# An attention kernel with a relative bias: the bias constants in steps of 64 queries, multiplied on the query side by VectorE

## The chip, the cores and the metric

The kernel runs on all 8 cores of one Trainium2 chip (trn2). Each core computes one sequence of the batch by itself, without talking to the others. The metric is the device time of the slowest core in microseconds (us); the time of a kernel is the median of its runs.

## What is computed

One transformer block on x of 8 x 512 x 128 in float32: layer norm, attention with 16 heads of 8 channels and a learned relative bias, a residual, then layer norm, a gated feed-forward part and a residual. Cut to the attention scores, around which the change is made:

```python
q, k, v = proj(wq, bq), proj(wk, bk), proj(wv, bv)      # 16 heads of 8
scores = einsum('bhqd,bhkd->bhqk', q, k) / sqrt(8)
n = query - key
bucket = n where n < 16, else 16 + int(log(n / 16) / log(128 / 16) * 16), at most 31; 0 for n < 0
attn = softmax(scores + rel_bias[bucket], axis=-1)      # rel_bias: 32 buckets x 16 heads
```

So the bias of a score hangs on the distance alone. It is one constant for keys behind the query (bucket 0), another one for all distances from 113 up (bucket 31), and runs through the buckets between.

## The kernel before

The heads go in 8 pairs. Scores are needed twice. First, 64 score tiles of 128 queries by 512 keys (two heads by four query blocks in a pair) give the row maxima: PE multiplies `q_stack` and `k_stack` into `ps_max` (max_scores, L582), and VectorE adds the bias from `bias_tab` and takes the maximum in one instruction (maximum, L1043), followed by a read of its accumulator into `maxes`, which the compiler adds as an instruction of its own. Second, 32 units of one key block of 128 keys by 512 queries for both heads give the exponentials: PE computes the scores again, transposed, into `ps_exp` (exp_scores, L635), adds the bias to them (L642), and ScalarE takes the exponential (L849). PE then multiplies these with the values (p_v, L670).

To keep precision, q and k are split into three bfloat16 parts, which are stacked with the products that count as 48 rows of a head; a pair fills 96 rows of the stacks. The rows behind them, from 96 on, carry what is added in exp_scores: two rows with the row maxima (SHIFT_ROW; -1 on the key side, the maximum's two parts on the query side), and then the rows of the constant part of the bias. That part is a step function: for key block j of 128 keys and all queries before the block (query below 128 j) the score has the bias of bucket 0 less that of bucket 31, a constant of the head, in three bfloat16 parts. That takes 3 blocks by 3 parts by 2 heads, 18 rows, so a stack has 116 rows (EXP_ROWS). On the query side these rows hold masks of ones, loaded once from `qconst` (L492). On the key side ScalarE multiplies masks from `bc_bits` with the constants in `k_scale`, one instruction for each pair (L928), at the first of the pair's eight ticks.

What the steps leave is the band near the diagonal, added by four more matmuls for each key block and head, one for each 32 keys (a chunk): a selection matrix times `band_tab`. A chunk's band starts at the block's first query and is 144, 176, 208 or 240 columns wide (128 at most in the last key block, where the queries end).

The constants themselves come early: PE multiplies a one-hot table with `rel_bias` (L711), ScalarE copies the result (L911), and POOL splits it into parts (L1220 to L1225) in the order in which its queue has it, ahead of the copies into `bias_tab` (L1231).

The order of the work is written out by hand. Each engine runs through the same list of ticks (`for t in range(TICKS)`). In tick t below 64, PE issues tile t and VectorE takes its maximum; in the same tick PE issues half of an exponential unit, from tick 11 on, and in odd ticks a step of p_v. `ps_max` has two buffers, so PE's tile n waits for the maximum of tile n-2. When a pair's eight maxima are there, POOL splits them into parts (split_shift, L1244), PE transposes them, and they go into rows 96 and 97 of `q_stack`: by ScalarE for the first two pairs (place_shift), by VectorE for the last (L1113), and for the others by ScalarE's copy_shift (L832) and a DMA that SP issues (load_shift, L466). On SP the loads of the pair after next stand in the same queue.

Of the kernel before, what the change touches and what calls it, by code (L numbers as in the profile page):

```python
# [39 lines left out]
CONSTS = PARTS * (NB - 1)  # L40
# [3 lines left out]
EXP_ROWS = CONST_ROW + 2 * CONSTS  # L44
# [50 lines left out]
BC_KEYS = BC_IDENT + P  # L95
BC_COLS = BC_KEYS + LEN
# [65 lines left out]
def float_constants():  # L162
    table = np.zeros((P, FC_COLS), np.float32)
    table[:, FC_IDENT:FC_IDENT + P] = np.eye(P)
    table[:, FC_MASK + 2] = -1.0
    for a in range(2):
        for row, _, part in const_rows(a):
            table[row, FC_MASK:FC_MASK + 3] = float(part >= 1), float(part == 2), 0.0
    return table


def bit_constants():
# [5 lines left out]
    for a in range(2):  # L178
        for row, j, _ in const_rows(a):
            bits[row, BC_KEYS + j * P:BC_KEYS + (j + 1) * P] = BF16_ONE  # L180
    bits[SHIFT_ROW:CONST_ROW, BC_KEYS:BC_KEYS + LEN] = BF16_ONE
# [3 lines left out]
def query_constants():  # L185

    bits = np.zeros((2 * CONSTS, 2, LEN), np.uint16)
    for a in range(2):
        for row, j, _ in const_rows(a):
            bits[row - CONST_ROW, a, :j * P] = BF16_ONE  # L190
    return bits
# [16 lines left out]
def attention_ffn_program(nc, x, weights, wo_rows, columns, bo_row, rel_bias, onehot, fconst, bconst, qconst,  # L208
                          select_bits, y):
    ctx = ExitStack()  # L210
    with ctx:
# [39 lines left out]
        k_const = sb("k_const", [P, PAIRS])  # L251
        k_const_part = sb("k_const_part", [P, PAIRS], BF16)
        k_const_less = sb("k_const_less", [P, PAIRS])
        k_scale = sb("k_scale", [P, PAIRS])
# [1060 lines left out]
```

## Time and profile before

| | us |
|---|---|
| median of three runs | 93.80 |
| lowest and highest of them | 93.72, 95.03 |
| the profiled execution, whole | 93.17 |
| its span on the slowest core (core 7), from the first instruction to the last | 91.4 |
| spans of the eight cores | 89.8 to 91.4 |

The profile shows the slowest core of one execution. Its times count from the start of the span. PE is TensorE's matmuls, PEld its weight loads, DVE VectorE, ACT ScalarE, POOL GpSimd, SP the queue that issues DMAs. A row of the timeline gives start, duration, engine, line, operation and output <- inputs; in square brackets the idle time of the engine ahead of it. Groups give the total busy time and the mean of one instruction in ns. The stretch of the 64 tiles runs from 15.86 to 65.53 us: tile t of the list is number t mod 8 of pair t div 8.

### The profile page before, as it was taken

Reading aid. Unit: us, or ns where it says so; the run is one execution under the profiler, and the core shown is the slowest. Engines: PE = TensorE matmul, PEld = TensorE weight load, DVE = VectorE, ACT = ScalarE, POOL = GpSimd, SP = SyncE. Lnnn points to the kernel's source line nnn. Section 1 sums busy time; section 2 is a strip of 40 time slices with the busy share of each in tenths; the row PEclk is TensorE's granted clock in tenths of the full one; section 3 lists DMA queues with packets and bytes.
Section 4 is the critical chain, followed back from the end, with each engine's and each line's share of the span. In section 5 each row is a group of like instructions: output and inputs, shape, how many; then the busy total and the mean of one; then the engine's idle time right before and its main releaser. Section 6 shows DMA issues by size and latency. Waiting matters only on the chain.

```text
span 91.4 us, 3015 instructions; the slowest of 8 cores (89.8 to 91.4 us)
## 1 busy us (share of the span) xinstructions
PE 83.2 (91%) x1224; PEld 47.9 (52%) x1224; DVE 69.7 (76%) x212; ACT 59.1 (65%) x92; POOL 28.6 (31%) x60
## 2 busy tenths in 40 slices
PE   5989899999999899999998999998999999999900
PEld 2233644445635334487534676444684798647800
DVE  4488098998599998989999989999656309884640
ACT  0476492466859998479895598976769940098500
POOL 7998968991071010045013110105100500000000
PEclk9999999999999999999999999999999999999999
DMA  2950855883699879540351460100100000000011
GB/s 52 188 116 10 79 153 121 56 171 78 51 157 318 164 166 227 91 81 22 89 46 27 91 45 8 25 11 5 25 11 0 7 0 0 0 0 0 7 57 61
DMA packets 8957, 6.44 MB, mean 70 GB/s; under 512 B 2829, under 2 KB 8846, under 8 KB 8942
## 3 DMA queue, kind: packets, MB, share of 16 engines
q1 hardware_dynamic: 8606, 6.03, 36.0%
q10 hardware_dynamic: 336, 0.20, 0.7%
q8 instruction: 10, 0.16, 0.7%
q14 instruction: 5, 0.04, 0.2%
HBM read 4.60 MB, written 1.48 MB: 67 GB/s over the span
## 4 chain that ended last, share of the span: by engine, by line
PE 58%; DVE 26%; DMA 4%; ACT 3%; issue 3%; POOL 0%; DVEq 0%; SPq 0%
DVE ps_max L1043 16%; PE ps_max L582 11%; PE ps_out L670 9%; PE ps_exp L635 8%; DMA rb_sb<-rel_bias 4%; PE ps_exp L642 3%; PE ps_max L543 3%; PE ps_exp L559 3%; ACT probs L849 2%; PE ps_max L809 2%; DVE maxes L1043 2%; PE ps_misc L670 2%; PE ps_out L762 2%; PE ps_max L679 2%; PE ps_exp L553 2%
## 5 line engine op out<-in xcount | busy, mean ns | idle before, releaser
L1043 DVE CUSTOM_DVE_ANT_0 ps_max<-ps_max,bias_tab 128x512 f32<-128x512 f32 x64 | 42.8, 712 | 3.3 <-PE ps_max L582 2.2
L849 ACT ACTIVATE probs<-ps_exp 128x1024 f32<-128x1024 f32 x32 | 32.5, 1024 | 9.5 <-PE ps_exp L642 9.2
L582 PE MATMUL ps_max<-k_stack,q_stack 96*32 96x512 bf16 x256 | 27.4, 384 | 1.3 <-DVE maxes L1043 1.0
L635 PE MATMUL ps_exp<-q_stack,k_stack 116*32 116x512 bf16 x256 | 26.7, 381 | 0.3 <-ACT probs L849 0.3
L642 PE MATMUL ps_exp<-band_tab,bc_bits 96*32 96x128 bf16 (+4 forms) x256 | 19.5, 240 | 0.0
L670 PE MATMUL ps_out<-probs,v_sb 128*32 128x256 f32 (+1 forms) x200 | 18.5, 404 | 0.0
L582 PEld LDWEIGHTS ps_max<-k_stack,q_stack 96*32 96x32 bf16 x256 | 7.7, 93 | 13.8 <-DVE maxes L1043 8.8
L642 PEld LDWEIGHTS ps_exp<-band_tab,bc_bits 96*32 96x32 bf16 x256 | 9.5, 97 | 3.4
L635 PEld LDWEIGHTS ps_exp<-q_stack,k_stack 116*32 116x32 bf16 x256 | 9.3, 95 | 3.5 <-ACT probs L849 1.3
L1244 POOL CAST shift_parts<-maxes 128x8 bf16<-128x8 f32 x8 | 1.5, 189 | 26.7 <-issue 16.1
L1043 DVE DVE_READ_ACCUMULATOR2_ANT maxes<- 128x1 f32 x64 | 9.0, 141 | 0.0
L670 PEld LDWEIGHTS ps_out<-probs,v_sb 128*32 128x32 f32 x200 | 7.1, 110 | 1.7
L1262 POOL TENSOR_TENSOR o_t<-o_t,inverse_wide 128x512 f32<-128x512 f32 x3 | 3.8, 1280 | 11.8 <-DVE inverse_wide L1064 11.8
L543 PE MATMUL ps_max<-warm 128*64 128x512 bf16 x14 | 6.4, 634 | 0.9 <-DVE warm L1069 0.9
L856 ACT ACTIVATE log_variance<-moments,eps_col 128x2 f32<-128x2 f32 x4 | 1.2, 297 | 7.4 <-DVE moments L994 7.2
L928 ACT ACTIVATE k_stack<-bc_bits,k_scale 20x512 bf16<-20x512 bf16 x8 | 5.6, 716 | 0.2
L1231 POOL COPY bias_tab<-near_bias 128x768 bf16<-128x768 bf16 x6 | 5.0, 873 | 0.0
L559 PE MATMUL ps_exp<-parts,sel_bits 128*32 128x128 bf16 (+2 forms) x54 | 4.2, 308 | 0.0
L543 PEld LDWEIGHTS ps_max<-warm 128*64 128x64 bf16 x14 | 2.1, 167 | 3.5 <-issue 2.5
L905 ACT ACTIVATE q_stack<-ps_exp 96x384 bf16<-96x384 f32 (+1 forms) x4 | 2.2, 540 | 2.1 <-PE ps_exp L559 2.1
L1052 DVE STREAM_TRANSPOSE sums_t<-ps_misc 128x256 f32<-128x256 f32 x1 | 0.5, 450 | 3.7 <-PE ps_misc L670 3.7
L1064 DVE STREAM_TRANSPOSE inverse_wide<-inverse_t 128x512 f32<-128x512 f32 (+1 forms) x5 | 3.0, 592 | 0.1
(143 smaller groups left out, 114.3 us busy)
## 6 DMA issues: line engine op xcount, KB each, us to landing
bias_tab<-bias_line_dram SPq DMA_DIRECT2D x8, 128.0 KB, 5.2
k_stack<-k_image SPq DMA_DIRECT2D x6, 96.0 KB, 3.2
q_stack<-q_image SPq DMA_DIRECT2D x12, 48.0 KB, 2.0
band_tab<-band_line_dram SPq DMA_DIRECT2D x3, 180.0 KB, 5.0
q_stack<-qconst SPq DMA_DIRECT2D x2, 144.0 KB
w_sb<-weights SPq DMA_DIRECT2D x2, 128.0 KB, 3.3
y<-y_sb SPq DMA_DIRECT2D x2, 128.0 KB, 2.2
k_image<-parts SPq DMA_DIRECT2D x1, 192.0 KB, 5.0
```

What stands on the lines that cost most here:

```text
L543: pe.matmul(bank[0:P // 2, :], warm[:, :], warm[:, :].unsqueeze(1).broadcast_to([P, 2 * LEN // P, P // 2]), start=True, stop=True)
L559: mm = pe.matmul(bank[c * CHUNK:(c + 1) * CHUNK, cols], selection(SEL_Q + ((part * FIRST_PAIRS + p) * 2 + a) * MAX_ROWS, c), parts[:, 0, p ...
L582: mm = pe.matmul(ps_max[n % 2][c * CHUNK:(c + 1) * CHUNK, :], q_stack[0:MAX_ROWS, 2 * p + a, first:first + CHUNK], k_stack[0:MAX_ROWS, p, ...
L635: pe.matmul(ps_exp[e % 2][c * CHUNK:(c + 1) * CHUNK, a, :], k_stack[0:EXP_ROWS, p, first:first + CHUNK], q_stack[0:EXP_ROWS, 2 * p + a, :] ...
L642: mm = pe.matmul(ps_exp[e % 2][c * CHUNK:(c + 1) * CHUNK, a, kb * P:kb * P + width], bits(slice(0, PARTS * CHUNK), BC_CHUNK, CHUNK), band, ...
L670: mm = pe.matmul(bank[32 * j:32 * j + 32, first:end], v_sb[:, kb, GH * g + j, :], probs[g % 2][:, j // 2, j % 2, kb, first:end], start=kb ...
L849: nc.scalar.activation(probs[g % 2][:, p % 2, :, kb, :], ps_exp[e % 2][:, :, :], ACT.Exp).then_inc(exped, 1)
L928: nc.scalar.activation(k_stack[MAX_ROWS:EXP_ROWS, p, :], bits(slice(MAX_ROWS, EXP_ROWS), BC_KEYS, LEN), ACT.Copy, scale=k_scale[MAX_ROWS:E ...
L1043: nc.vector.tensor_tensor_reduce(ps_max[n % 2][:, :], ps_max[n % 2][:, :], window, 1.0, -3.0e38, ALU.add, ALU.max, maxes[p % 2][:, a, qb:q ...
L1064: nc.vector.transpose(inverse_wide[:, b.start * QUAD:b.stop * QUAD], inverse_t[:, b].unsqueeze(2).broadcast_to([P, b.stop - b.start, QUAD] ...
L1231: nc.gpsimd.tensor_copy(tab, near).then_inc(late_tab_filled, 1)
L1262: nc.gpsimd.tensor_tensor(o_t[g][:, :], o_t[g][:, :], inverse_wide[:, :], ALU.mult).then_inc(o_normed, 1)
```

## The change

The constant part now goes in steps of 64 queries: 7 steps by 3 parts, 21 rows (CONSTS), shared by the two heads of a pair, since the constants move to the query side, which each head has for itself. EXP_ROWS becomes 119. The key side gets the masks, loaded once for all pairs (`kconst`, with -1 in the two shift rows). On the query side VectorE multiplies masks from `bc_bits` with the constants in `q_scale`, one instruction for each head, behind the maximum of ticks 5 and 7 of each pair (CONST_TICKS). That instruction also writes the two shift rows, so whatever writes the maxima there waits for it. ScalarE's eight instructions are gone. With finer steps the bands of the upper two chunks of each key block start 64 queries later. The one-hot product is one matmul and not two.

```diff
-CONSTS = PARTS * (NB - 1)
+STEP = 64
+STEPS = LEN // STEP
+CONSTS = PARTS * (STEPS - 1)
-EXP_ROWS = CONST_ROW + 2 * CONSTS
+EXP_ROWS = CONST_ROW + CONSTS
+CONST_TICKS = (5, 7)
...
             def load_shift(p):
+                sp.wait_ge(q_const_ready, 2 * (p + 1))
                 sp.wait_ge(shift_copied, p - FIRST_LOADED + 1)
...
-            for a in range(2):
-                sp.dma_start(q_stack[CONST_ROW:EXP_ROWS, a::2, :].bitcast(U16), bass.AP(
-                    qconst.tensor, a * LEN, [[2 * LEN, 2 * CONSTS], [0, PAIRS], [1, LEN]])).then_inc(q_const_loaded, 16)
+            sp.dma_start(k_stack[SHIFT_ROW:EXP_ROWS, :, :].bitcast(U16), bass.AP(
+                kconst.tensor, 0, [[LEN, EXP_ROWS - SHIFT_ROW], [0, PAIRS], [1, LEN]])).then_inc(k_const_loaded, 16)
...
-                    pe.wait_ge(k_const_ready, p + 1)
+                    pe.wait_ge(q_const_ready, 2 * (p + 1))
...
                 for c in range(CHUNKS):
-                    width = min(BAND - (P - CHUNK) + c * CHUNK, LEN - kb * P)
-                    first = (2 * p + a) * BAND + BAND - 1 - (P - CHUNK - c * CHUNK)
+                    skip = c * CHUNK // STEP * STEP
+                    width = min(BAND - (P - CHUNK) + c * CHUNK, LEN - kb * P) - skip
+                    first = (2 * p + a) * BAND + BAND - 1 - (P - CHUNK - c * CHUNK) - skip
...
-                    for a in range(2):
-                        mm = pe.matmul(ps_exp[1][0:EXP_ROWS, 0, 0:PAIRS],
-                                       onehot_sb[:, BAND_LINE + a * EXP_ROWS:BAND_LINE + (a + 1) * EXP_ROWS],
-                                       rb_sb[:, a::2], start=a == 0, stop=a == 1)
-                    mm.then_inc(const_projected, 1)
+                    pe.matmul(ps_exp[1][0:EXP_ROWS, 0, 0:HEADS], onehot_sb[:, BAND_LINE:BAND_LINE + EXP_ROWS],
+                              rb_sb[:, :], start=True, stop=True).then_inc(const_projected, 1)
...
             def place_shift(p):
                 for a in range(2):
+                    act.wait_ge(q_const_ready, 2 * p + a + 1)
...
-                if t % TILES == 0 and t < MAX_TICKS:
-                    p = t // TILES
-                    nc.scalar.activation(k_stack[MAX_ROWS:EXP_ROWS, p, :], bits(slice(MAX_ROWS, EXP_ROWS), BC_KEYS, LEN),
-                                         ACT.Copy, scale=k_scale[MAX_ROWS:EXP_ROWS, p:p + 1]).then_inc(k_const_ready, 1)
...
+                if t % TILES in CONST_TICKS and t < MAX_TICKS:
+                    h = 2 * (t // TILES) + CONST_TICKS.index(t % TILES)
+                    if h == 0:
+                        dve.wait_ge(bc_loaded, 16)
+                        dve.wait_ge(q_scale_ready, 1)
+                    nc.vector.tensor_scalar(q_stack[SHIFT_ROW:EXP_ROWS, h, :], bits(slice(SHIFT_ROW, EXP_ROWS), BC_QUERIES, LEN),
+                                            q_scale[SHIFT_ROW:EXP_ROWS, h:h + 1], None, ALU.mult
+                                            ).then_inc(q_const_ready, 1)
```

On VectorE, from tile 5 of the second pair to the third pair's first tile, the queue reads so before (each tile is the maximum, "ISA ps_max,maxes", and the accumulator read, "ISA maxes"; maxes1 is the second pair's buffer, maxes0 the third's):

```order
L1043 ISA ps_max,maxes1<-ps_max,bias_tab 128x512
L1043 ISA maxes1 128x1
L1043 ISA ps_max,maxes1<-ps_max,bias_tab 128x512
L1043 ISA maxes1 128x1
L1043 ISA ps_max,maxes1<-ps_max,bias_tab 128x512
L1043 ISA maxes1 128x1
L1043 ISA ps_max,maxes0<-ps_max,bias_tab 128x512
```

and so after:

```order
L1033 ISA ps_max,maxes1<-ps_max,bias_tab 128x512
L1033 ISA maxes1 128x1
L1104 TENSOR_SCALAR q_stack<-bc_bits,q_scale 23x512
L1033 ISA ps_max,maxes1<-ps_max,bias_tab 128x512
L1033 ISA maxes1 128x1
L1033 ISA ps_max,maxes1<-ps_max,bias_tab 128x512
L1033 ISA maxes1 128x1
L1104 TENSOR_SCALAR q_stack<-bc_bits,q_scale 23x512
L1033 ISA ps_max,maxes0<-ps_max,bias_tab 128x512
```

One new instruction stands behind the accumulator read of tile 5 and one behind that of tile 7; the order of the others is the same.

On PE, half of an exponential unit between two score tiles reads so before (L582 the tile, L635 the scores, L642 the four bands):

```order
L582 MATMUL ps_max<-k_stack,q_stack 32x512 x4
L635 MATMUL ps_exp<-q_stack,k_stack 32x512 x4
L642 MATMUL ps_exp<-band_tab,bc_bits 32x144
L642 MATMUL ps_exp<-band_tab,bc_bits 32x176
L642 MATMUL ps_exp<-band_tab,bc_bits 32x208
L642 MATMUL ps_exp<-band_tab,bc_bits 32x240
```

and so after:

```order
L579 MATMUL ps_max<-k_stack,q_stack 32x512 x4
L632 MATMUL ps_exp<-q_stack,k_stack 32x512 x4
L640 MATMUL ps_exp<-band_tab,bc_bits 32x144
L640 MATMUL ps_exp<-band_tab,bc_bits 32x176
L640 MATMUL ps_exp<-band_tab,bc_bits 32x144
L640 MATMUL ps_exp<-band_tab,bc_bits 32x176
```

The number of matmuls and their order stay; the last two bands of the four are 64 columns narrower.

## Rows read from the trace of the kernel before

**Rows 1.** The page, parts 1 and 2: busy time, and 40 equal slices.

```profile
PE 83.2 (91%) x1224; PEld 47.9 (52%) x1224; DVE 69.7 (76%) x212; ACT 59.1 (65%) x92; POOL 28.6 (31%) x60
...
PEclk9999999999999999999999999999999999999999
```

**Rows 2.** Waits: engine, line <- whom it waited for: us in total, times, longest.

```profile
ACT probs L849 <- PE ps_exp L642: 9.2, 15, 1.1
PEld ps_max L582 <- DVE maxes L1043: 8.8, 29, 0.7
...
PEld ps_exp L635 <- ACT probs L849: 1.3, 3, 0.6
```

**Rows 3.** VectorE by stretch: stretch, its length, busy us (instructions), clock, DMA share, GB/s.

```profile
25.00:65.53 40.53, 38.68 (x112) 1.00 0.46 90
```

**Rows 4.** Timeline of VectorE, nine places in the stretch of the tiles.

```profile
25.00 0.70 DVE L1043 CUSTOM_DVE_ANT_0 ps_max<-ps_max,bias_tab 128x512 f32<-128x512 f32 x1 [0.64 <-PE ps_max L582]
25.62 0.14 DVE L1043 DVE_READ_ACCUMULATOR2_ANT maxes<- 128x1 f32 x1
...
26.27 0.73 DVE L1043 CUSTOM_DVE_ANT_0 ps_max<-ps_max,bias_tab 128x512 f32<-128x512 f32 x1
26.91 0.14 DVE L1043 DVE_READ_ACCUMULATOR2_ANT maxes<- 128x1 f32 x1
26.91 0.73 DVE L1043 CUSTOM_DVE_ANT_0 ps_max<-ps_max,bias_tab 128x512 f32<-128x512 f32 x1
...
28.21 0.14 DVE L1043 DVE_READ_ACCUMULATOR2_ANT maxes<- 128x1 f32 x1
28.44 0.70 DVE L1043 CUSTOM_DVE_ANT_0 ps_max<-ps_max,bias_tab 128x512 f32<-128x512 f32 x1
...
39.64 0.14 DVE L1043 DVE_READ_ACCUMULATOR2_ANT maxes<- 128x1 f32 x1
40.14 0.70 DVE L1043 CUSTOM_DVE_ANT_0 ps_max<-ps_max,bias_tab 128x512 f32<-128x512 f32 x1 [0.35 <-PE ps_max L582]
...
44.30 0.14 DVE L1043 DVE_READ_ACCUMULATOR2_ANT maxes<- 128x1 f32 x1
44.45 0.70 DVE L1043 CUSTOM_DVE_ANT_0 ps_max<-ps_max,bias_tab 128x512 f32<-128x512 f32 x1
...
47.77 0.25 DVE L1059 RECIPROCAL inverse_t<-sums_t 128x16 f32<-128x16 f32 x1
47.94 0.67 DVE L1043 CUSTOM_DVE_ANT_0 ps_max<-ps_max,bias_tab 128x512 f32<-128x512 f32 x1
...
52.58 0.14 DVE L1043 DVE_READ_ACCUMULATOR2_ANT maxes<- 128x1 f32 x1
52.95 0.70 DVE L1043 CUSTOM_DVE_ANT_0 ps_max<-ps_max,bias_tab 128x512 f32<-128x512 f32 x1 [0.23 <-PE ps_max L582]
```

**Rows 5.** Groups by line and shape, VectorE and ScalarE: count, busy us, mean ns.

```profile
L928 ACT ACTIVATE k_stack<-bc_bits,k_scale 20x512 bf16<-20x512 bf16 x8 | 5.6, 716 | 0.2
...
L1043 DVE CUSTOM_DVE_ANT_0 ps_max<-ps_max,bias_tab 128x512 f32<-128x512 f32 x64 | 42.8, 712 | 3.3 <-PE ps_max L582 2.2
...
L1014 DVE TENSOR_SCALAR zn<-x,moments,rstd 128x128 f32<-128x128 f32 x4 | 1.2, 342 | 0.0
...
L999 DVE TENSOR_SCALAR less_half<-moments 128x2 f32<-128x2 f32 x4 | 0.8, 188 | 0.0
...
L1101 DVE CAST parts<-qk_f 128x384 bf16<-128x384 f32 x1 | 0.3, 346 | 0.0
```

**Rows 6.** Line 1014, early in the kernel: duration ns min/median/max, first and last start.

```profile
L1014 DVE TENSOR_SCALAR xn<-x_in,moments,rstd x4: 341/442/809, 6.6 to 8.3; 128x128 f32<-128x128 f32 x4
```

**Rows 7.** Timeline of POOL: its copies into the bias table.

```profile
15.50 4.98 POOL L1231 COPY bias_tab<-near_bias 128x768 bf16<-128x768 bf16 x6
```

**Rows 8.** The page, part 5, then groups by line and shape: PE's bands.

```profile
L642 PE MATMUL ps_exp<-band_tab,bc_bits 96*32 96x128 bf16 (+4 forms) x256 | 19.5, 240 | 0.0
...
L642 PE MATMUL ps_exp<-band_tab,bc_bits 96*32 96x240 bf16 x48 | 12.8, 266 | 0.0
...
L642 PE MATMUL ps_exp<-band_tab,bc_bits 96*32 96x176 bf16 x48 | 11.5, 240 | 0.0
```

**Rows 9.** The chain that ended last, in order of time: start, us, what.

```profile
11.57 0.50 PE ps_exp L711 x4
```

**Rows 10.** Timeline of VectorE, ScalarE, VectorE, POOL: behind the third and the last pair.

```profile
33.67 0.14 DVE L1043 DVE_READ_ACCUMULATOR2_ANT maxes<- 128x1 f32 x1
...
36.04 0.25 ACT L832 ACTIVATE shift_rows<-ps_misc 16x128 bf16<-16x128 f32 x1
...
65.39 0.14 DVE L1043 DVE_READ_ACCUMULATOR2_ANT maxes<- 128x1 f32 x1
...
65.59 0.19 POOL L1244 CAST shift_parts<-maxes 128x8 bf16<-128x8 f32 x1 [2.13 <-DVE maxes L1043]
```

**Rows 11.** Timeline of VectorE: line 1014 in the second layer norm.

```profile
81.39 0.60 DVE L1014 TENSOR_SCALAR zn<-x,moments,rstd 128x128 f32<-128x128 f32 x2
```

More of the change, by code:

```diff
@@ L84 @@
 ACT_FILLS = 2
-ONEHOT_COLS = BAND_LINE + 2 * EXP_ROWS
+ONEHOT_COLS = BAND_LINE + EXP_ROWS
 FC_IDENT, FC_MASK = 0, P
-FC_COLS = P + 3
+FC_COLS = P + PARTS - 1
 BC_CHUNK = 0
 BC_IDENT = BC_CHUNK + CHUNK
-BC_KEYS = BC_IDENT + P
-BC_COLS = BC_KEYS + LEN
+BC_QUERIES = BC_IDENT + P
+BC_COLS = BC_QUERIES + LEN
 SEL_K = 0
@@ L141, with const_rows @@
 TICKS = TILES + EXP_LAG + 2 * (2 * NB * LAST + LAST_PV_UNITS[-1]) + 2
-def const_rows(a):
-    return [(CONST_ROW + CONSTS * a + PARTS * (j - 1) + part, j, part)
-            for j in range(1, NB) for part in range(PARTS)]
+def const_rows():
+    return [(CONST_ROW + PARTS * (j - 1) + part, j, part) for j in range(1, STEPS) for part in range(PARTS)]
 def onehot_constants():
@@ L154, in onehot_constants @@
         table[BUCKETS - 1, u] -= 1.0
-    for a in range(2):
-        for row, _, _ in const_rows(a):
-            table[0, BAND_LINE + a * EXP_ROWS + row] = 1.0
-            table[BUCKETS - 1, BAND_LINE + a * EXP_ROWS + row] = -1.0
+    for row, _, _ in const_rows():
+        table[0, BAND_LINE + row] = 1.0
+        table[BUCKETS - 1, BAND_LINE + row] = -1.0
     return table
@@ L164, in float_constants @@
     table[:, FC_IDENT:FC_IDENT + P] = np.eye(P)
-    table[:, FC_MASK + 2] = -1.0
-    for a in range(2):
-        for row, _, part in const_rows(a):
-            table[row, FC_MASK:FC_MASK + 3] = float(part >= 1), float(part == 2), 0.0
+    for row, _, part in const_rows():
+        table[row, FC_MASK:FC_MASK + 2] = float(part >= 1), float(part == 2)
     return table
@@ L176, in bit_constants, with key_constants @@
     bits[:, BC_IDENT:BC_IDENT + P] = BF16_ONE * np.eye(P, dtype=np.uint16)
[L178 to L181, printed above, removed]
-    return bits
[L185 to L190, printed above, removed]
+    for row, j, _ in const_rows():
+        bits[row, BC_QUERIES:BC_QUERIES + j * STEP] = BF16_ONE
+    return bits
+def key_constants():
+    bits = np.zeros((EXP_ROWS - SHIFT_ROW, LEN), np.uint16)
+    bits[:SHIFTS] = BF16_LESS_ONE
+    for row, j, _ in const_rows():
+        bits[row - SHIFT_ROW, j * STEP:(j + 1) * STEP] = BF16_ONE
     return bits
@@ L205, in selections, with attention_ffn_program @@
     return bits
-def attention_ffn_program(nc, x, weights, wo_rows, columns, bo_row, rel_bias, onehot, fconst, bconst, qconst,
+def attention_ffn_program(nc, x, weights, wo_rows, columns, bo_row, rel_bias, onehot, fconst, bconst, kconst,
                           select_bits, y):
@@ L250, in attention_ffn_program @@
         band_tab = sb("band_tab", [PARTS * CHUNK, HEADS, BAND], BF16)
[L251 to L254, printed above, removed]
+        q_const = sb("q_const", [P, HEADS])
+        q_const_part = sb("q_const_part", [P, HEADS], BF16)
+        q_const_less = sb("q_const_less", [P, HEADS])
+        q_scale = sb("q_scale", [P, HEADS])
         q_stack = sb("q_stack", [P, HEADS, LEN], BF16)
@@ L322, in attention_ffn_program @@
         band_loaded = [sem(f"band_loaded{n}") for n in range(2)]
-        const_copied, k_scale_ready, k_const_ready = (
-            sem("const_copied"), sem("k_scale_ready"), sem("k_const_ready"))
+        const_copied, q_scale_ready, q_const_ready = (
+            sem("const_copied"), sem("q_scale_ready"), sem("q_const_ready"))
         warm_ready, q_zeroed, wq_scaled = sem("warm_ready"), sem("q_zeroed"), sem("wq_scaled")
@@ L1111, in _ @@
                     for a in range(2):
+                        dve.wait_ge(q_const_ready, 2 * p + a + 1)
                         dve.wait_ge(rows_transposed, 2 * DIRECT_PAIRS.index(p) + a + 1)
```

29 lines of the change are left out of this document (12 added, 17 removed).

## The prediction

> **What bounds the kernel now.** I read the page's first two parts, then the waits, then VectorE by stretches, then VectorE row by row. PE is busy 91% of the span, and its granted clock stands at the upper of its two levels (2.4 GHz) in every slice [rows 1]. But a busy PE is not a PE that sets the pace: in the waits PE stands 8.8 us in 29 places for VectorE's maxima (`maxes`, L1043) [rows 2]. ScalarE waits 9.2 us for PE; PE waits for ScalarE only 1.3 us in 3 places [rows 2]. So ScalarE is the engine with room. From the twelfth score tile to the last (25.00 to 65.53) VectorE is busy 38.68 of 40.53 us: 1.85 us of idle time in all [rows 3]. The reader is to see there that VectorE is nearly full in that stretch and PE, which takes the tiles two at a time, alternates with it. Before 25.00 the chain runs on PE (the set-up of the first two pairs), and VectorE has idle time: 0.64 us ahead of the tile at 25.00 alone [rows 4]. After 65.53 VectorE has little to do.
>
> The finer picture is VectorE's rows [rows 4]. The accumulator read of one tile starts (26.91) at the same instant as the maximum of the next, and a back-to-back tile takes 0.65 us from start to start. At the start of a pair, where the maximum has several semaphores to wait for, it is 0.23 us later (28.21 to 28.44); the widest gap behind a tile where the change puts work is 0.50 us (39.64 to 40.14), where PE is late.
>
> **The change part by part.**
>
> *ScalarE loses eight instructions* (L928), 0.716 us each [rows 5], 5.7 us in all. They lie beside 9.2 us of waiting for PE; what could come back is at most the 1.3 us for which PE waits on exponentials [rows 2]. I count 0, bound 0 to 1.3.
>
> *VectorE gains sixteen* TENSOR_SCALAR of 23 rows by 512 bf16, behind tiles 5 and 7 of each pair (first order block). Two fall into the first pair, where the idle time ahead of 25.00 takes them up; the last one stands behind tile 63, beside POOL's split and PE's transposes, before VectorE's next work. The first may be held by POOL: the TENSOR_SCALAR of L1014 takes 341 ns alone, but up to 809 ns beside POOL [rows 6], and POOL copies tables from 15.50 for 4.98 us [rows 7]; the idle time before 25.00 covers that too. Thirteen are left in the full stretch.
>
> What does one cost? The trace has no such instruction. Nearest rows [rows 5]: TENSOR_SCALAR with pointer scalars, 128 f32 elements, 342 ns; a cast to bf16 of 384 elements, 346 ns; a TENSOR_SCALAR of two elements, 188 ns, so most of a short one is fixed. By the cast's slope, (346-188)/382 = 0.41 ns per element, 512 elements take 0.188+0.21 = 0.40 us; with 16-bit on both sides perhaps less. I take 0.35 us. The second question is how much overlaps. From below: the reciprocal, 0.25 us long, put in behind an accumulator read, delays the next maximum only 0.17 us (47.77 to 47.94 [rows 4]), because it starts with the read and the next maximum starts before it ends. From above: one that ran element by element as the maxima do would cost 0.71 us [rows 5]. Every instruction in this stretch starts at partition 0; the new ones start at partition 96, and no row shows one beside the other overlapping. I take the whole duration, with no overlap: it waits for the accumulator read to end, and the next maximum waits for it.
>
> The Trainium skill, "VectorE: DVE Perf Modes", section "Two Vector instructions with no wait between them", says in my words that a Vector instruction whose operands start in another group of 32 partitions than the last ones waits until all earlier ones are finished. No run here shows it so far; it speaks against this change, and goes further than my sum, as the second rival says.
>
> Sum for the stretch: 13 x 0.35 = 4.55 us. In three of the thirteen places (behind tile 5 of the second, third and fourth pair; 26.91 is the first) the next maximum now starts with the accumulator read, so 0.14 us of overlap is lost as well: 0.42. Together 4.97. Against it stands the idle time of 1.85 us, of which some lies where nothing is put. Used wholly it leaves 3.1. The places themselves have less, each counted from the end of the accumulator read, 0.14 us after its start: four pair starts 0.23 - 0.14 = 0.09 each, the widest 0.36, and the other five from 0.01 (44.30 to 44.45) to 0.23 (52.58 to 52.95), 0.5 together; 1.2 in all, which leaves 3.75. I take the middle, **+3.4 us**.
>
> *PE's bands get narrower* (second order block): 144, 176, 208, 240 columns become 144, 176, 144, 176, and in the last key block 128, 128, 64, 64 instead of four of 128. The four write four different groups of 32 partitions and run beside each other: 256 of them at a mean of 240 ns make 19.5 us of busy time [rows 8], a third of the product. So the widest tells: 176 columns and not 240, 240 against 266 ns [rows 8]. That is 0.026 us in 48 groups (three key blocks by sixteen heads), 1.25 us if PE set the pace everywhere, 0 where the first, unchanged one does, and 0 in the last key block, where the widest stays. It is PE's time, and VectorE sets the pace now more than before. I take **-0.15**, bounds -1.25 to 0.
>
> *The set-up on PE*: one product instead of two for the constants, which the trace shows as four matmul records of 0.50 us on the chain [rows 9]; two of them, **-0.25 us**, and the chain from there to 25.00 stays on PE. Bounds -0.25 to 0.
>
> *Moved waits, cost nothing.* The shift row may now only be written behind the constants, so SP's load_shift waits for q_const_ready, with the next pair's stack and table loads queued behind it. VectorE finishes a pair's second instruction some 0.5 us behind its last tile, but ScalarE's copy, for which that DMA waits anyhow, comes at 36.04 where the pair's last accumulator read is at 33.67 [rows 10]: 1.9 us of cover. The scales come from POOL's short chain of 16 columns instead of 8, done before its copies at 15.50 [rows 7]; the first use is behind tile 5, four us later. One constant load of 188 KB replaces two of 144 KB and needs no more time than they. After 65.39 the same steps follow as before (POOL at 65.59 [rows 10]), though POOL may be held by the last new instruction, 0 to 0.35 us.
>
> Sum: 3.4 - 0.15 - 0.25 = +3.0. The profiled execution took 93.17 us (span 91.4 and 1.8 around it), so 96.2; the three runs have the median 93.80, 0.6 above it. I put the time at **96.4 us**.
>
> The Trainium skill, "VectorE: DVE Perf Modes", section "The perf-mode tier table", gives tensor_scalar on bf16 in SBUF four elements a cycle, 693 ns for 2048. An estimate from that page for 512 elements is 693 - 1536/(4 x 0.96) = 293 ns; the sum by it would be 13 x 0.06 = 0.8 us lower, 95.6.
>
> **The rivals.**
>
> *1. The new instructions overlap as others do* (not slower). Each then adds only what the start-to-start time of such a short one is: between the reciprocal's 0.17 and 0.26 us, since two TENSOR_SCALAR of L1014 take 0.60 us together where one takes 0.34 [rows 11]. The free time counts from the start of the accumulator read, so 0.23 at a pair's start covers nearly all of it, and what remains is three times the whole amount and the difference in some others: 0.5 to 1.2 us. Less 0.4 for PE: 93.3 to 94.0, **93.8 us** with the higher base. For it: all neighbouring Vector rows overlap by some 0.08 us. Against it: none of them changes the start partition.
>
> *2. They cost more, by their neighbours too.* If a change of start partition holds the instruction behind it, the accumulator read after the next maximum is held as well: it starts 0.08 us later (a maximum is 0.70 us long, its read now starts after 0.62 [rows 4]). 13 x 0.43 + 0.42 - 1.5 - 0.4 = +4.1, **97.5 us**. This is what the rule of the skill's section named above gives, taken to the letter; the traces so far neither bear it out nor speak against it.
>
> *3. PE sets the pace and the change relieves it* (faster). From the point where an instruction costs less than 0.2 us, it vanishes in the gaps; then PE's 1.25, the 0.25 of the set-up and ScalarE's 1.3 count: -2.8, **90.6 us** with the higher base. For it: PE is busy 91% of the span. Against it: PE's 8.8 us of waits for VectorE.
>
> **How the numbers follow.** My forecast gets 0.40, rival 1 0.33, rival 2 0.18, rival 3 0.09. 2% of 93.8 is 1.9 us, about what a measurement of this kernel tells from no change: slower above 95.7, faster below 91.9. Slower: 0.36 of the forecast's 0.40 and all of rival 2, 0.54. Faster: 0.06 of rival 3 and 0.02 of rival 1, 0.08. The same: the rest, 0.38. The range reaches from 93.4, which takes in most of rival 1, to 98.4, where rival 2 stands with 0.40 us for each instruction and the idle time of the places alone; the forecast's own is 95.2 to 97.5. One element at a time (0.71 us each) would go to about 101 and is left out, as is most of rival 3.
>
> **What would show it.** In the profile after: sixteen TENSOR_SCALAR on VectorE of 0.30 to 0.40 us, each starting 0.14 us behind an accumulator read's start, and the next maximum not before its end; VectorE's idle time in the stretch near zero; PE's waits on `maxes` grown by some us; ScalarE's waits for PE grown by more than 5 us. The first tile some 0.25 us earlier. I am wrong if the next maximum starts before the new instruction ends (rival 1), if the stretch from the twelfth tile to the last grows by less than 2 us, or if it grows by much more than 13 times what one costs.

## The result and the profile after

| | us |
|---|---|
| before, median of four runs | 93.94 (93.72 to 95.03) |
| after, median of four runs | 100.84 (100.72 to 101.44) |
| the ratio, with its 95% interval | 1.073 (1.0615 to 1.0845) |
| the profiled execution after, whole | 101.44 |
| its spans on the eight cores | 94.7 to 98.7 |

The change costs 6.9 us. The direction was forecast, the size was not: 96.4 us was predicted, with a range up to 98.4.

First the page, parts 1 and 2, as in [rows 1]. It shows core 7, whose span of 98.5 us is 0.2 us below that of the slowest, core 0:

```profile
PE 84.2 (86%) x1222; PEld 46.2 (47%) x1222; DVE 77.4 (79%) x228; ACT 53.8 (55%) x84; POOL 28.8 (29%) x60
...
PE   6896999976699897969979799978897989999950
...
PEclk9999999999755899999999999999999999999998
```

PE is busy for 86% and not 91%, and the granted clock, which stood at the upper level in every slice before, falls in slices 11 to 14 (25 to 34 us; a slice is 2.5 us). PE idles just ahead of that, in slices 10 and 11. The waits, as in [rows 2], from here on of core 0:

```profile
ACT probs L845 <- PE ps_exp L640: 19.3, 24, 1.9
PEld ps_max L579 <- DVE maxes L1033: 13.4, 30, 1.9
...
DVE ps_max L1033 <- DMA bias_tab<-bias_line_dram: 2.0, 1, 2.0
```

PE's waits for maxima grew from 8.8 to 13.4 us, as forecast. The last row is new: VectorE waits for a table once, for 2 us. VectorE's timeline has the place (behind tile 7) and, further down, what the new instructions (L1104) do to their neighbours, to be read against [rows 4]:

```profile
22.08 0.35 DVE L1104 TENSOR_SCALAR q_stack<-bc_bits,q_scale 23x512 bf16<-23x512 bf16 x1
24.45 0.70 DVE L1033 CUSTOM_DVE_ANT_0 ps_max<-ps_max,bias_tab 128x512 f32<-128x512 f32 x1 [2.02 <-DMA bias_tab<-bias_line_dram]
...
36.27 0.73 DVE L1033 CUSTOM_DVE_ANT_0 ps_max<-ps_max,bias_tab 128x512 f32<-128x512 f32 x1
36.91 0.14 DVE L1033 DVE_READ_ACCUMULATOR2_ANT maxes<- 128x1 f32 x1
37.09 0.35 DVE L1104 TENSOR_SCALAR q_stack<-bc_bits,q_scale 23x512 bf16<-23x512 bf16 x1
37.47 0.70 DVE L1033 CUSTOM_DVE_ANT_0 ps_max<-ps_max,bias_tab 128x512 f32<-128x512 f32 x1
38.19 0.08 DVE L1033 DVE_READ_ACCUMULATOR2_ANT maxes<- 128x1 f32 x1
38.19 0.69 DVE L1033 CUSTOM_DVE_ANT_0 ps_max<-ps_max,bias_tab 128x512 f32<-128x512 f32 x1
```

The new instruction starts 0.18 us behind the read's start, 0.04 after the read's end; the next maximum starts 0.38 us later, 0.03 after the new one's end; and that maximum's read comes 0.72 us behind it, not 0.62 to 0.65. Nothing overlaps, on either side, for two steps. This is the forecast's picture and, in the late read, rival 2's.

Why is the table late? The DMA issues on SP, of after (start, duration of the issue):

```profile
9.20 0.25 SPq L489 DMA_DIRECT2D k_stack<-kconst  x1
9.90 6.96 SPq L492 DMA_DIRECT2D band_line_dram<-band_parts  x1
16.92 2.33 SPq L450 DMA_DIRECT2D k_image<-parts  x3
19.29 0.43 SPq L434 DMA_DIRECT2D bias_tab<-bias_line_dram  x1
```

and of before:

```profile
9.38 0.79 SPq L492 DMA_DIRECT2D q_stack<-qconst  x2
10.22 0.43 SPq L495 DMA_DIRECT2D band_line_dram<-band_parts  x1
11.89 1.86 SPq L453 DMA_DIRECT2D k_image<-parts  x3
13.79 0.42 SPq L437 DMA_DIRECT2D bias_tab<-bias_line_dram  x1
```

The constant load itself is issued in 0.25 us, but the small DMA behind it takes 6.96 us to issue and not 0.43 (3.93 to 7.02 us on the eight cores), and everything behind it on SP is some 5 to 6 us late, the second pair's table with it. The chain that ended last runs through this place:

```profile
9.90 6.96 SPq L492
16.92 0.70 SPq L450
...
18.28 0.96 SPq L450
19.29 5.14 DMA bias_tab<-bias_line_dram
24.45 0.70 DVE ps_max L1033
```

Last, the stretches of core 0 around the wait (length; then busy us of PE, PEld, DVE, ACT, POOL; granted clock; DMA share; GB/s), and the whole stretch of VectorE, on core 0 from tile 11 to the last, as in [rows 3]:

```profile
24.00:26.00 2.00, 0.69 (x9) 0.26 (x10) 1.52 (x5) 1.17 (x3) 0.00 (x0) 1.00 0.80 165
26.00:28.00 2.00, 2.00 (x16) 1.02 (x20) 0.80 (x3) 0.28 (x1) 0.38 (x1) 0.52 0.45 89
28.00:30.00 2.00, 2.00 (x32) 1.08 (x28) 1.52 (x5) 0.66 (x1) 1.36 (x2) 0.50 0.74 170
...
32.00:34.00 2.00, 2.00 (x44) 1.57 (x38) 1.92 (x6) 1.14 (x2) 0.39 (x2) 0.77 0.94 280
...
27.78:74.15 46.37, 44.41 (x125) 0.94 0.35 81
```

PE works 0.69 of 2 us at full clock while it waits; then it is busy without a gap, at 0.50, the lower level, until 33 us. On core 4, where the issue was held for 3.93 us alone, VectorE did not wait for the table, the clock stayed at 1.00, and the same stretch took 45.55 us; core 4's span is 94.7 where core 0's is 98.7. A held queue costs time without the clock too: on core 2, where the issue was held for 5.11 us, VectorE waited 0.6 us for the table, PE waited 1.4 us for `band_tab`, a later load on the same queue, ahead of its first exponential unit, the clock stayed at 1.00, and the span is 96.9. So the 6.9 us look like two things: VectorE's instructions on every core, and a queue that is held, with a late table on seven of the eight cores and a fall of the clock behind it on five.

### The profile page after: what moved, and what is told of

Its sections match the earlier page's. It is cut to its first block, busy times and chain, and to the rows that moved or that the text cites. A ratio compares the mean times of both kernels' runs of the same rounds, so it can differ in the third digit from the quotient of the medians.

```text
span 98.5 us, 3029 instructions; the slowest of 8 cores (94.7 to 98.7 us)
## 1 busy us (share of the span) xinstructions
PE 84.2 (86%) x1222; PEld 46.2 (47%) x1222; DVE 77.4 (79%) x228; ACT 53.8 (55%) x84; POOL 28.8 (29%) x60
## 4 chain that ended last, share of the span: by engine, by line
PE 32%; DVE 29%; DMA 23%; issue 5%; POOL 4%; ACT 2%; SPq 1%; ACTq 1%; DVEq 0%
DVE ps_max L1033 17%; DMA band_line_dram<-band_parts 12%; PE ps_exp L632 8%; PE ps_max L579 7%; PE ps_out L668 6%; DMA col_sb<-columns 5%; DMA band_tab<-band_line_dram 3%; DMA q_stack<-shift_rows 3%; DVE q_stack L1104 3%; PE ps_exp L640 2%; DVE maxes L1033 2%; PE ps_max L804 2%; PE ps_misc L668 2%; PE ps_max L677 2%; POOL band_f L1209 1%
## 5 line engine op out<-in xcount | busy, mean ns | idle before, releaser
L1033 DVE CUSTOM_DVE_ANT_0 ps_max<-ps_max,bias_tab 128x512 f32<-128x512 f32 x64 | 43.5, 704 | 4.6 <-PE ps_max L579 2.7
L579 PE MATMUL ps_max<-k_stack,q_stack 96*32 96x512 bf16 x256 | 28.6, 408 | 5.6 <-DVE maxes L1033 5.3
L632 PE MATMUL ps_exp<-q_stack,k_stack 119*32 119x512 bf16 x256 | 27.8, 406 | 2.0 <-DMA q_stack<-shift_rows 0.9
L640 PE MATMUL ps_exp<-band_tab,bc_bits 96*32 96x144 bf16 (+3 forms) x256 | 18.3, 236 | 0.0
L668 PE MATMUL ps_out<-probs,v_sb 128*32 128x256 f32 (+1 forms) x200 | 17.7, 404 | 0.0
L632 PEld LDWEIGHTS ps_exp<-q_stack,k_stack 119*32 119x32 bf16 x256 | 9.4, 101 | 5.4 <-issue 1.3
L1033 DVE DVE_READ_ACCUMULATOR2_ANT maxes<- 128x1 f32 x64 | 8.1, 127 | 0.3
L668 PEld LDWEIGHTS ps_out<-probs,v_sb 128*32 128x32 f32 x200 | 6.2, 110 | 2.1
L1104 DVE TENSOR_SCALAR q_stack<-bc_bits,q_scale 23x512 bf16<-23x512 bf16 x16 | 6.3, 391 | 0.5
L540 PE MATMUL ps_max<-warm 128*64 128x512 bf16 x14 | 5.1, 526 | 0.9 <-DVE warm L1059 0.9
```

Of the source, the lines that this page charges most:

```text
L540: pe.matmul(bank[0:P // 2, :], warm[:, :], warm[:, :].unsqueeze(1).broadcast_to([P, 2 * LEN // P, P // 2]), start=True, stop=True)
L579: mm = pe.matmul(ps_max[n % 2][c * CHUNK:(c + 1) * CHUNK, :], q_stack[0:MAX_ROWS, 2 * p + a, first:first + CHUNK], k_stack[0:MAX_ROWS, p, ...
L632: pe.matmul(ps_exp[e % 2][c * CHUNK:(c + 1) * CHUNK, a, :], k_stack[0:EXP_ROWS, p, first:first + CHUNK], q_stack[0:EXP_ROWS, 2 * p + a, :] ...
L640: mm = pe.matmul(ps_exp[e % 2][c * CHUNK:(c + 1) * CHUNK, a, kb * P + skip:kb * P + skip + width], bits(slice(0, PARTS * CHUNK), BC_CHUNK, ...
L668: mm = pe.matmul(bank[32 * j:32 * j + 32, first:end], v_sb[:, kb, GH * g + j, :], probs[g % 2][:, j // 2, j % 2, kb, first:end], start=kb ...
L1033: nc.vector.tensor_tensor_reduce(ps_max[n % 2][:, :], ps_max[n % 2][:, :], window, 1.0, -3.0e38, ALU.add, ALU.max, maxes[p % 2][:, a, qb:q ...
```

## The experiments

### The load in two pieces, and in 24 rows

```diff
-            sp.dma_start(k_stack[SHIFT_ROW:EXP_ROWS, :, :].bitcast(U16), bass.AP(
-                kconst.tensor, 0, [[LEN, EXP_ROWS - SHIFT_ROW], [0, PAIRS], [1, LEN]])).then_inc(k_const_loaded, 16)
+            for first, end in ((SHIFT_ROW, SHIFT_ROW + 16), (SHIFT_ROW + 16, EXP_ROWS)):
+                sp.dma_start(k_stack[first:end, :, :].bitcast(U16), bass.AP(
+                    kconst.tensor, (first - SHIFT_ROW) * LEN, [[LEN, end - first], [0, PAIRS], [1, LEN]])
+                             ).then_inc(k_const_loaded, 16)
```

> The changed kernel with its constant load of 23 rows issued as two, of 16 rows and of 7; nothing else differs. Theory A (the load of 23 rows holds SP's queue: the next DMA took 4 to 7 us to issue where it took 0.43 before; so the table of the second pair comes late, PE idles beside tile 8, and the granted clock falls to 0.5 for some 7 us on several cores): the next DMA issues within 1 us, VectorE does not wait for bias_tab at tile 8, the granted clock stays at 1.00 on all cores, spans 94 to 95.5, time 96.5 to 97.5 us. Theory B (the queue is held by the bytes of the load, however it is cut, or by what stands ahead of it): the queue is held as long as before, time 100 to 101. Theory C (the clock falls for VectorE's fuller queue and not for the load): the queue is free but the clock still falls on some cores between 24 and 34 us, time 99 to 101. The Trainium skill, DMA: Bandwidth & Descriptors, section Why a DMA increments its semaphore by 16 and not by 1, says that a transfer is spread over the largest number of engines up to 16 that divides its slowest dimension of more than one; 23 is prime, so one engine; by it theory A.

Measured 98.05 us, ratio 1.0428 (1.0348 to 1.0508); spans 94.6 to 96.1, clock 0.991 to 0.999. The DMA behind the load takes 0.31 to 0.38 us to issue on all cores, nothing waits for the second table, and the clock never falls (page, part 2; then VectorE from tile 11 to the last, core 7):

```profile
PEclk9999999999999999999999999999999999999997
```

```profile
25.95:71.50 45.55, 44.10 (x125) 1.00 0.37 73
```

Theory A holds, B and C fall; the time is half a microsecond above A's range. The load cost 100.84 - 98.05 = 2.8 us; the ratios to the kernel before, 1.073 and 1.0428, say the same. The stretch of the tiles is still 45.55 us, as on core 4 of the changed kernel, so VectorE's share is all still there.

The second run leaves it one DMA and adds a row of zeros, 24 and not 23:

```diff
-EXP_ROWS = CONST_ROW + CONSTS
+EXP_ROWS = CONST_ROW + CONSTS + 1
```

> The changed kernel with one more row of zeros in the stacks, 24 rows to load and not 23, still in one DMA, now 192 KB and not 184; the product is the same, its matmuls take 120 rows and not 119. Theory A (the count of rows decides over how many engines the load goes): the next DMA on SP issues within 1 us, the clock stays, 97.5 to 98.6 us as with the load in two pieces. Rival (two DMAs go faster than one, whatever the rows): the queue is held 4 to 7 us as with 23 rows, 100 to 101.5 us.

Measured 97.93 us, ratio 1.0514 (1.0459 to 1.0569), against 93.46 us of before in this set. The next DMA issues in 0.33 to 0.37 us on all cores, though the load is 8 KB larger:

```profile
9.21 0.32 SPq L489 DMA_DIRECT2D k_stack<-kconst  x1
9.90 0.33 SPq L492 DMA_DIRECT2D band_line_dram<-band_parts  x1
```

So the count of rows decides, not the bytes and not the number of DMAs. The Trainium skill, "DMA: Bandwidth & Descriptors", section "Why a DMA increments its semaphore by 16 and not by 1", says that a transfer runs on the largest number of engines up to 16 that divides the slowest dimension: 1 for 23 rows, 12 for 24, 9 for the 18 of before. The rows agree with it. How many engines took part is not in them.

### The same trap laid in the kernel before

```diff
-            for a in range(2):
-                sp.dma_start(q_stack[CONST_ROW:EXP_ROWS, a::2, :].bitcast(U16), bass.AP(
-                    qconst.tensor, a * LEN, [[2 * LEN, 2 * CONSTS], [0, PAIRS], [1, LEN]])).then_inc(q_const_loaded, 16)
+            sp.dma_start(q_stack[CONST_ROW:CONST_ROW + 1, 0::2, :].bitcast(U16), bass.AP(
+                qconst.tensor, 0, [[2 * LEN, 1], [0, PAIRS], [1, LEN]])).then_inc(q_const_loaded, 16)
+            for a in range(2):
+                first = a
+                sp.dma_start(q_stack[CONST_ROW + first:EXP_ROWS, 1 - a::2, :].bitcast(U16), bass.AP(
+                    qconst.tensor, (1 - a) * LEN + 2 * LEN * first, [[2 * LEN, 2 * CONSTS - first], [0, PAIRS], [1, LEN]])
+                             ).then_inc(q_const_loaded, 16)
```

> The kernel before, with one of its two constant loads of 18 rows issued as one row and then, last of the three, 17 rows; nothing else differs, the bytes are the same. Theory A (a count of rows that has no divisor holds SP's queue): the DMA behind the 17 rows takes 3 to 6 us to issue where it took 0.43, everything behind it on SP comes that much later, tile 8 waits for its table, the clock falls on some cores, time 95.5 to 97.5 us against 93.9. Theory B (the size of the load counts, not its rows): no change, 93.6 to 94.4 us. Theory C (VectorE's fuller queue is needed for the clock to fall): the queue is held, but the clock stays and the time grows by 0 to 1 us.

Measured 98.97 us, ratio 1.0525 (1.0417 to 1.0633): the mechanism of theory A, with 1.5 us more than its range. SP's queue and the stretches of core 6 (columns as above):

```profile
10.05 0.77 SPq L495 DMA_DIRECT2D q_stack<-qconst  x2
10.87 3.97 SPq L499 DMA_DIRECT2D band_line_dram<-band_parts  x1
```

```profile
40.00:42.00 2.00, 0.00 (x0) 0.00 (x0) 0.00 (x0) 0.00 (x0) 0.00 (x0) 0.94 0.88 155
42.00:44.00 2.00, 1.51 (x21) 0.87 (x25) 0.23 (x1) 0.00 (x0) 0.00 (x0) 0.50 0.51 143
44.00:46.00 2.00, 2.00 (x31) 1.59 (x27) 0.71 (x3) 1.58 (x2) 1.08 (x4) 0.50 0.00 0
```

PE's weight loads, at the end of the wait:

```profile
42.49 0.11 PEld L639 LDWEIGHTS ps_exp<-q_stack,k_stack 116*32 116x32 bf16 x4 [3.70 <-DMA q_stack<-shift_rows]
```

The issue is held 3.00 to 4.88 us on the eight cores. Tile 8 waits 2.13 us for its table on core 6, as expected. The clock stays at 1.00 there; on cores 3, 4, 5 and 7 it falls at this place, to 0.50 to 0.59 from 26 to 30 us. What I had not expected is the second place, where the queue, still late, brings the shift rows of a pair late, PE waits 3.7 us and the other engines stand as well, and the clock falls behind that. VectorE's queue is the old one here, so theory C is out again: the clock needs no fuller VectorE. On core 2 the issue was held 3.00 us, the clock stayed at 1.00, and the span was 89.9 us, that of the kernel before.

### The constants on other engines

Both runs have the load in two pieces. ScalarE first, at ticks 0 and 4:

```diff
-CONST_TICKS = (5, 7)
+CONST_TICKS = (0, 4)
...
+                    nc.scalar.activation(q_stack[SHIFT_ROW:EXP_ROWS, h, :], bits(slice(SHIFT_ROW, EXP_ROWS), BC_QUERIES, LEN),
+                                         ACT.Copy, scale=q_scale[SHIFT_ROW:EXP_ROWS, h:h + 1]).then_inc(q_const_ready, 1)
```

> The first of these kernels (load in two pieces), with the sixteen constant instructions taken from VectorE and given to ScalarE as activations with a scale, at the ticks 0 and 4 of each pair; the bands stay narrow. Theory A (each of the sixteen costs VectorE 0.55 us and more, because it waits for the read ahead of it and the maximum waits for it, and VectorE sets the pace): VectorE's stretch from tile 11 to tile 63 shrinks by 13 x 0.55 less its old idle time, some 4 to 5 us, and the time is 92.5 to 94 us, since ScalarE waits for PE long enough to take 16 x 0.72 us. Rival (ScalarE is held where PE needs its exponentials): PE waits for probs by more than 3 us in all, time 94.5 to 96.5. Rival (PE set the pace all along and the constants on VectorE cost little): time as in the first of these kernels, within 1 us.

Measured 93.35 us, ratio 0.9941 (0.9899 to 0.9984), that is 4.7 us less than with the constants on VectorE. ScalarE's sixteen take 714 ns each and its waits for PE shrink from 18.1 to 4.3 us, while PE's waits for probs stay small:

```profile
L927 ACT ACTIVATE q_stack<-bc_bits,q_scale 23x512 bf16<-23x512 bf16 x16 | 11.2, 714 | 0.4
```

```profile
PEld ps_max L581 <- DVE maxes L1042: 7.5, 23, 0.7
ACT probs L847 <- PE ps_exp L642: 4.3, 8, 1.2
...
PEld ps_exp L634 <- ACT probs L847: 1.8, 4, 0.6
```

Then POOL, each pair's two instructions behind the split of the maxima of the pair before:

```diff
+            def constants(p):
+                for h in (2 * p, 2 * p + 1):
+                    nc.gpsimd.tensor_scalar(q_stack[SHIFT_ROW:EXP_ROWS, h, :], bits(slice(SHIFT_ROW, EXP_ROWS), BC_QUERIES, LEN),
+                                            q_scale[SHIFT_ROW:EXP_ROWS, h:h + 1], None, ALU.mult
+                                            ).then_inc(q_const_ready, 1)
+                    pool.wait_ge(q_const_ready, h + 1)
```

> The first of these kernels, with the sixteen constant instructions taken from VectorE and given to POOL, each pair's two behind the split of the maxima of the pair before. Theory A (as in the run on ScalarE): 92.5 to 94 us. Rival (POOL's instructions slow VectorE's beside them, as the TENSOR_SCALAR of the first layer norm took up to 809 ns beside POOL where 341 alone): the maxima beside POOL's sixteen are longer than 0.70 us, time 94 to 96. Rival (POOL is slow, over 1 us each, and the split of the maxima comes late): PE waits for the shift rows, time above 95.

Measured 96.19 us, ratio 1.0192 (1.008 to 1.0305): slower than before, though the interval leaves open by how much. The second rival has it: POOL takes 1.57 us each, and the first pair's maxima are split at 23.09 us on core 3, behind two of them.

```profile
L1244 POOL TENSOR_SCALAR q_stack<-bc_bits,q_scale 23x512 bf16<-23x512 bf16 x16 | 25.0, 1565 | 1.6 <-issue 0.2
```

```profile
19.80 3.22 POOL L1244 TENSOR_SCALAR q_stack<-bc_bits,q_scale 23x512 bf16<-23x512 bf16 x2 [0.16 <-issue]
23.09 0.19 POOL L1237 CAST shift_parts<-maxes 128x8 bf16<-128x8 f32 x1
```

PE works 0.38 of the 2 us from 22 to 24 there, and is then at 0.76, 0.50, 0.50 and 0.53 of its clock until 32 us: the same fall, a third time, behind another wait. On cores 1 and 7, where PE waits 0.9 us for the split and not 2.0 as on core 3, the clock stays at 1.00. The maxima beside POOL are not longer (709 ns in the mean), so the first rival falls.

### Why VectorE's instructions cost so much

To the kernel with ScalarE's constants, sixteen instructions of the same kind are added on VectorE that write a scratch tile; the three runs differ in the partitions.

```diff
+                if t % TILES in (5, 7) and t < MAX_TICKS:
...
+                    rows = slice(0, EXP_ROWS - SHIFT_ROW)
+                    nc.vector.tensor_scalar(const_free[rows, h % 4, :], bits(rows, BC_QUERIES, LEN),
+                                            q_scale[rows, h:h + 1], None, ALU.mult)
```

> The kernel with the constants on ScalarE, and beside them sixteen instructions on VectorE of the kind and place of the changed kernel's, whose results go to a scratch tile that nothing reads: inputs and output in partitions 96 to 118. To be compared with the next run, which differs in the partitions alone. Theory A (the start partition holds the neighbours): each starts 0.17 us behind the start of the read ahead of it, the next maximum starts 0.38 us later, and its read 0.72 us behind it where it is 0.62 to 0.65 elsewhere; so some 0.55 us each, 13 of them in the full stretch less the idle time: 96.5 to 98 us. Rival (the hold came of the writes into q_stack, which PE reads, and not of the partitions): 94 to 95.5, and the next maximum starts 0.17 to 0.26 us behind the new instruction.

> The same with inputs and output of the sixteen scratch instructions in partitions 0 to 22. Theory A (the start partition holds the neighbours): each starts with the read ahead of it, the next maximum starts 0.17 to 0.30 us behind it, its read at the usual 0.62 to 0.65 us; some 0.2 to 0.3 us each, 93.8 to 95.3 us, at least 1.5 us under the run on partitions 96 to 118. Rival (any TENSOR_SCALAR between a read and a maximum is held so): the same rows and the same time as on partitions 96 to 118, within 0.6 us. By the Trainium skill, VectorE: DVE Perf Modes, section Two Vector instructions with no wait between them, theory A holds.

> The run with scratch instructions on VectorE once more, now in partitions 32 to 54. Theory A (any start other than that of the neighbours holds): the rows and the time of partitions 96 to 118, 97.5 to 98.7 us. Rival (only the last group of partitions, or one that another engine uses meanwhile, holds): the rows and the time of partitions 0 to 22, 93 to 94.5 us.

| partitions of the sixteen | us | ratio, 95% interval |
|---|---|---|
| 96 to 118 | 98.18 | 1.0466 (1.041 to 1.0523) |
| 32 to 54 | 97.68 | 1.0461 (1.0412 to 1.051) |
| 0 to 22 | 93.71 | 0.9952 (0.9888 to 1.0015) |

The first time is 0.2 us above its expected range and the last 0.1 us below. The stretch from tile 11 to the last tells the same: on the core with the shortest one it takes 41.0 us without the sixteen, 41.1 with them in partitions 0 to 22, 45.2 in 32 to 54 and 45.3 in 96 to 118.

VectorE's rows with partitions 32 to 54, and with 0 to 22 (core 7 of each):

```profile
35.71 0.14 DVE L1043 DVE_READ_ACCUMULATOR2_ANT maxes<- 128x1 f32 x1
35.88 0.34 DVE L1115 TENSOR_SCALAR const_free<-bc_bits,q_scale 23x512 bf16<-23x512 bf16 x1
36.24 0.70 DVE L1043 CUSTOM_DVE_ANT_0 ps_max<-ps_max,bias_tab 128x512 f32<-128x512 f32 x1
36.96 0.08 DVE L1043 DVE_READ_ACCUMULATOR2_ANT maxes<- 128x1 f32 x1
```

```profile
32.97 0.13 DVE L1043 DVE_READ_ACCUMULATOR2_ANT maxes<- 128x1 f32 x1
32.97 0.34 DVE L1115 TENSOR_SCALAR const_free<-bc_bits,q_scale 23x512 bf16<-23x512 bf16 x1
33.24 0.68 DVE L1043 CUSTOM_DVE_ANT_0 ps_max<-ps_max,bias_tab 128x512 f32<-128x512 f32 x1
33.85 0.13 DVE L1043 DVE_READ_ACCUMULATOR2_ANT maxes<- 128x1 f32 x1
```

The instruction is as long in both (0.34 us). In partitions 0 to 22 it starts with the read, and the next maximum starts 0.27 us behind it; in the others 0.17 us behind the read's start, 0.36 to the maximum, and a late read. The time follows: in ratio to the kernel before, 0.9941 without the sixteen becomes 0.9952 in partitions 0 to 22, and 1.0461 and 1.0466 in the others. The writes into `q_stack` have no part in it, nor the last group of partitions alone. The Trainium skill, "VectorE: DVE Perf Modes", section "Two Vector instructions with no wait between them", has a Vector instruction wait for all earlier ones when an operand starts in another group of 32 partitions than the last one did. All three runs agree with it, the late read included: it is the next instruction whose result goes to SBUF behind the one that moved the start.

### The bands

The bands as wide as before, with the constants on ScalarE and then on VectorE:

```diff
-                    skip = c * CHUNK // STEP * STEP
+                    skip = 0
```

> The kernel with the constants on ScalarE, with the bands as wide as before the change (144, 176, 208, 240 columns); so the upper two bands of a block add columns that belong to the constants, and the output is another one. It prices the narrower bands where VectorE no longer has the constants. Theory A (PE sets part of the pace, narrower bands are worth up to 48 x 0.026 us): 0.3 to 1.3 us slower than with narrow ones, 93.7 to 94.7. Rival (the bands are worth nothing): within 0.3 us of 93.35.

> The changed kernel with its load in two pieces and VectorE's constants, with the bands as wide as before the change; again another output. Theory A (VectorE sets the pace, so the bands are worth little): within 0.4 us of the same kernel with narrow bands, 97.8 to 98.5. Rival (the bands are worth as much here): 0.6 to 1.3 us more, 98.7 to 99.4.

Measured 93.35 us, ratio 0.9945 (0.99 to 0.9989), and 98.47 us, ratio 1.0493 (1.0429 to 1.0556). With narrow bands the ratios were 0.9941 and 1.0428, and both differences lie inside the intervals, so the times show no cost. The traces are finer. With ScalarE's constants the stretch from tile 11 to the last takes 41.20 us at its shortest with wide bands and 41.00 with narrow ones, and from there to the end of the span it is 24.70 to 24.76 us against 24.52 to 24.64. With VectorE's the stretch takes 45.60 against 45.55, the rest 24.68 to 24.79 against 24.52 to 24.60. So narrow bands are worth 0.3 to 0.4 us with ScalarE's constants, the low end of theory A, and 0.2 with VectorE's, most of that behind the tiles.

### What the runs point to

One load of 24 rows and the constants on ScalarE, each edit as above.

> What the runs point to: the changed kernel with the constants on ScalarE and 24 rows in one load; nothing left out. If both causes are found, 92.8 to 93.6 us, 0.2 to 1% under the kernel before; if PE or ScalarE has a cost that the other runs hid, 94 to 95.

Measured 92.92 us against 93.46 of before in the same set, ratio 0.9956 (0.9922 to 0.999): under both kernels, by half a per cent of the old one and some 8 us of the changed one. Half a per cent is less than the 2% that the prediction takes for no change, and it is not gained in the tiles: the stretch from tile 11 to the last takes 41.0 to 41.1 us on all cores here, 0.5 more than the 40.53 of before [rows 3]. The traced executions differ behind the last tile, with 24.5 to 24.6 us to the end of the span against 25.3 to 25.9, and most of that lies behind the output's two stores, as the last section says; its cause is open.

## Why the prediction was wrong

*The step that failed* is "One constant load of 188 KB replaces two of 144 KB and needs no more time than they". I compared bytes (the 188 are 184 when counted as the 144 are); the rows (23 for 18) decide. The load cost 2.8 us, and nothing in the sum, the bounds or the rivals stood for it. On the slowest core it came in two parts. Against core 4, core 0 is 4.0 us longer; of these 1.4 lie between tile 0 and tile 8 (8.52 against 7.08 us), where the table is late, 1.3 between tile 8 and tile 63 (48.95 against 47.61), where the clock is low, and the rest ahead of tile 0, where cores of every kernel differ by as much. On core 2 the clock has no part in it: it loses 0.5 us at tile 8 and 1.6 behind it, 1.3 of them at tile 12, where PE waits for `band_tab`.

*VectorE's sixteen*: the forecast's mechanism, no overlap, was right; what each costs was sized too small. Each was to cost 0.35 us with no overlap; the rows show 0.41 (0.03 us stand on either side of it), and 0.08 for the late read, which the forecast left to rival 2. By the prediction's own sum, 13 x 0.49 + 0.42 - 1.5 = +5.3 for the stretch, where +3.4 was forecast; measured 45.55 - 40.53 = +5.0 ([rows 3] and the run with the load in two pieces). That run's 98.05 us stands 0.55 above rival 2's 97.5, which I gave 0.18. Without the load the time would have been inside the range, but by the range's width and through rival 2's mechanism, and 1.65 us from the forecast. Rival 1 is refuted in these partitions, and is what happens in partitions 0 to 22.

*The first pair* was to take up its two instructions in idle time. It did so in part: from tile 0 to tile 11 core 7 took 9.14 us before and 9.35 with the load in two pieces, core 2 of the latter 9.90, where the first instruction, beside POOL's copies, took 0.90 us and not 0.35.

*The bands*, forecast at -0.15: the traces give 0.2 us with VectorE's constants, so that fits, and the bound of -1.25 is refuted. *ScalarE's removal*, counted 0: no run takes the eight instructions away alone, so this is not shown. With sixteen in their place the stretch is 0.5 us longer than before, while the time is 0.6% less, for what comes behind the tiles. *The product in the set-up*, -0.25: not shown. Tile 0 starts between 14.5 and 16.8 us, differently on the cores of every kernel, so a difference of 0.25 us is hard to tell; the earliest core has it at 14.75 and 14.79 us in the two kernels with the old product and at 14.55 to 14.61 in ten of the eleven with the new one, which fits. *Rival 3* (PE sets the pace) is refuted: the time went up with VectorE's instructions, and the bands bring 0.2 to 0.4 us and not 1.25.

The signs named beforehand: TENSOR_SCALAR of 0.35 to 0.38 us in the full stretch, 0.17 to 0.18 us behind a read's start (0.14 was named), the next maximum behind their end, PE's longer waits and ScalarE's (9.2 to 18.1 us in the run with the load in two pieces) all came. VectorE's idle time fell to 1.45 us only (45.55 less 44.10), and the stretch grew by 5.0, more than 13 times 0.35 (4.55), though perhaps not the "much more" that was named as a sign of error.

## What to carry to other kernels

Before one DMA is replaced by another, compare the divisors of their row counts and not only their bytes, and read how long the *next* DMA on the same queue takes to issue: a load that nobody waits for can hold the loads behind it. A short Vector instruction between long ones that overlap should start in their partitions; otherwise its price is its whole length, and its neighbours' overlap besides. When one engine waits for long (ScalarE 18.1 us here) and another is full, a job that either can do may belong on the first, even if it takes twice as long there, as it did here.

## What the runs showed of the hardware that was not expected

- A load of 184 KB in 23 rows let the next DMA of 25.5 KB on SP take 3.9 to 7.0 us to issue; in 24 rows (192 KB) 0.33 to 0.37.
- On the slowest cores of three kernels a wait of PE, at three different places (1.7 us in the changed kernel, 2.0 with POOL's constants, 3.4 with 17 rows), was followed by a granted clock of 0.50 for some 5 to 7 us in which PE was busy almost throughout. A late table can thus cost more than its wait. It need not: behind 1.4 us on core 2 of the changed kernel and 1.3 us on core 6 with 17 rows the clock stayed at 1.00.
- POOL takes 1.57 us for a TENSOR_SCALAR of 23 by 512 bf16 that VectorE does in 0.35 and ScalarE in 0.71.
- In the profiled execution of the kernel before, 3.3 to 3.8 us lie between the issue of the output's two stores and the end of a core's span; in every other one, that of the kernel before with 17 rows too, 2.6 to 2.8. Its cause is open, and so is whether other executions of the kernel before have it: no trace of them is kept, and the shortest span of a core in them, 89.6 us, is close to the 89.8 of this one. Spans against that execution can be up to 1 us off, which is why stretches, and times measured side by side, are compared here.
